# Attention with a top-100 threshold: the count of scores above it moves from GpSimd to VectorE

## The chip, the cores and the metric

One core of one Trainium2 chip runs the whole model in one launch. The metric is the device time of that launch in microseconds; the times given are medians of several executions, and one further execution was taken with the profiler.

## The reference

An audio tower in float32 on 16 clips of 250 frames (16 batches of 250 tokens, 192 channels): a token stage (Fourier power, mel filters, logarithm), then two layers, each an attention and a mixture of experts, each with a layer normalisation ahead of it and a residual behind it. The change is in the attention of the first layer:

```python
attn = jnp.einsum('bhnd,bhmd->bhnm', q, k) * SCALE          # 12 heads of 16 channels
kth = jax.lax.top_k(attn, TOPK)[0][..., -1:]                # TOPK = 100 of 250 keys
attn = jnp.where(attn >= kth, attn, -jnp.inf)
attn = jax.nn.softmax(attn, axis=-1)
out = jnp.einsum('bhnm,bhmd->bhnd', attn, v)
```

So each of 16 x 12 x 250 rows of 250 scores needs its exact 100th largest value.

## The kernel before, in words

The kernel is written engine by engine: TensorE, VectorE, ScalarE and GpSimd each have their own instruction stream, and semaphores tie them together. The order of the work is written out by hand. The attention works in units of four heads of one batch, that is, eight tiles of 125 rows x 250 keys; there are 48 units (`UNITS`). Time is cut into slots (`periods`, L130; each engine's `a_period` is one slot). In each slot every engine works on several units of different age: TensorE makes the scores of the newest, the thresholds of three are stepped, the last but one is ranked, the oldest is finished. A slot has four parts, s = 0 to 3, one for each head of the oldest unit. Six slots in the middle stand in a loop of six trips on each engine (`Fori` in `periods`, L135); the slots ahead of it and behind it are written out. The loops over batches of the later stages are built by `batches` (L101, its `Fori` at L105).

How a row's 100th value is found: a first guess from the maximum and the mean of the row (`a_start`, L1195), then three corrections (`a_steps`, L1229). For each, ScalarE counts how many scores lie on either side of the threshold (`a_count`, L953; a Sign with an accumulator, eight instructions of 125x250, L967) and VectorE steps the threshold by interpolation. With the last threshold GpSimd (`a_above`, L450) makes a mask of the scores at or above it (L461, eight instructions, bfloat16) and adds the mask's two halves (L466); VectorE sums the halves to a count (`number`, L1293), and from it has the rank that the 100th value has below the threshold. If for all rows of a unit it is within a window of 16, the short way holds (`a_top`, L1353): VectorE takes the masked scores away (L1362), finds the 16 largest that are left in two rounds of eight (L1367, L1371, L1375), picks the one of the right rank (L1380), and multiplies the exponentials by the comparison with it (L1389), which releases TensorE. Between these passes `a_top` places pieces of other work ("beside"): the stepping beside part 0, the guess for a new unit beside part 1, the ranking of the last but one beside part 2. If a row is outside the window, the flag `bad` is set (L1313). TensorE sums it over the partitions by a small matmul (`a_flag`, L609, L614) into bank 6, VectorE copies it (L1322), loads it into a register at the next slot's start and branches (`a_full`, L1324, L1333); the body behind the branch is a full search, 13 rounds written out in a loop over eight tiles. A small memset (`carry`, L1134) stands ahead of the next piece of work in several places, so that a wait is at the memset.

GpSimd's stream in a slot is `a_above`, then `a_pad` (L430): it spreads q into a padded copy for the scores (L441). TensorE's slot (`a_period`, L665) in part s: transposes of the probabilities of the part before (L624), released by L1389; in every third slot, at s = 3, the output projection of a finished batch (L658, into bank 7); the new scores (L604); q and k of the next unit; the products with v (L638), which wait for ScalarE's copy (L977); at the end of part 3 the flag. ScalarE's slot (L992) in part s: exponentials (L985), from s = 1 on a count, the copy of the transposed probabilities (L977), the copy of the scores (L950), at s = 2 q and k (L932). Every third slot of VectorE also divides (L1394), adds the residual (L1159) and takes the statistics.

Of the kernel before, what the change touches and what calls it, by code (L numbers as in the profile page):

```python
# [15 lines left out]
ALU = mybir.AluOpType  # L16
# [84 lines left out]
def batches(eng, body):  # L101

    body(0, 0, True, False)
    body(1, 1, False, False)
    with eng.Fori(2, B - 2, 2) as i:  # L105
        body(i, 0, False, False)
        body(i + 1, 1, False, False)
    body(B - 2, 0, False, False)
    body(B - 1, 1, False, True)
# [20 lines left out]
def periods(eng, body):  # L130

    for b in (0, 1):
        for g in range(3):
            body(b, g, b)
    with eng.Fori(2, B - 2, 2) as i:  # L135
# [15 lines left out]
def build(nc, d, out):  # L151
    with ExitStack() as ctx:
# [85 lines left out]
        halfsum = own([P, UT * N // 4], late).bitcast(mybir.dt.bfloat16).rearrange("p (t n) -> p t n", t=UT)  # L238
        way = own([P, UT], late)
        off = own([P, 3, UT], late)  # L240
        picked = own([P, 2, 16], late)
# [100 lines left out]
        mk_set, halfsum_set = sem("mk_set"), sem("halfsum_set")  # L342
# [69 lines left out]
        def _(pool):  # L412
# [17 lines left out]
            def a_pad(u):  # L430

                n = u[3]
                pool.wait_ge(qk_set, n + 1)
                ge(pool, halfsum_set, n - 4)
                ge(pool, s_ps, UH * (n - 1))
                if isinstance(n, int) and n == 0:
                    pool.wait_ge(pads_set, 1)
                pool.tensor_tensor(carrier[0:1, 1:2], carrier[0:1, 2:3], carrier[0:1, 2:3], ALU.add)
                for s in range(UH):
                    r = 32 * s  # L440
                    ins = pool.tensor_copy(qz[r:r + 32, qk_slot(u), s, :], qk[r:r + 32, qk_slot(u), 0, 0:N])  # L441
                ins.then_inc(qz_set, 1)

            a_pad(unit(0, 0, 0, 0))

            def carry():

                pool.tensor_tensor(carrier[0:1, 3:4], carrier[0:1, 2:3], carrier[0:1, 2:3], ALU.add)  # L448

            def a_above(u):  # L450

                n, ub = u[3:]
                m = n_par(u)
                padded = n + 5
                pool.wait_ge(qz_set, min(padded, UNITS) if isinstance(n, int) else padded)
                pool.wait_ge(step_set, n + 3)
                ge(pool, p_set, UH * (n - 1))
                ge(pool, halfsum_set, n)
                carry()
                for t in range(UT):  # L460
                    ins = pool.tensor_scalar(mk[:, m, t, :], s_sb[:, ub, t, 0:N],  # L461
                                             thr[:, (m + 4) % 2, 3, t:t + 1], None, ALU.is_ge)
                ins.then_inc(mk_set, 1)
                pool.wait_ge(mk_set, n + 1)
                ge(pool, bad_set, n)
                pool.tensor_tensor(halfsum, mk[:, m, :, 0:N // 2], mk[:, m, :, N // 2:N],  # L466
                                   ALU.add).then_inc(halfsum_set, 1)

            def a_period(b, g, p):
                if unit(b, g, p, 4):  # L470
                    a_above(unit(b, g, p, 4))
                if unit(b, g, p, -1):
                    a_pad(unit(b, g, p, -1))

# [46 lines left out]
        def _(pe):  # L521
# [87 lines left out]
            def a_flag(n):  # L609

                pe.wait_ge(bad_set, n + 1)
                ge(pe, bad_read, n)

                pe.matmul(bank[6][0:1, 2 * N:2 * N + 1], bad[:], ones_col[0:P, :],  # L614
                          start=True, stop=True).then_inc(bad_ps, 1)

            def a_pt(u, s):
# [47 lines left out]
            def a_period(b, g, p):  # L665
                new, after, old, last = (unit(b, g, p, k) for k in (0, -1, 5, 6))
                for s in range(UH):

                    was = (old, s - 1) if s else (last, UH - 1)
                    if was[0]:  # L670
                        a_pt(*was)
                    if g == 2 and s == 3 and has(b - 2):
                        a_proj(b - 2)
                    if new:
                        a_scores(new, s)
                    if s == 1 and after:
                        a_qk(after)
                    if g == 1 and s == 1 and has(b + 1):
                        ge(pe, v_set, b)
                        x_transpose(0, b + 1, 1 - p)  # L680
                    if was[0]:
                        a_pv(*was)
                    if g == 2 and s == 0 and has(b):
                        a_v(b, p)
                    if g == 2 and s == 1 and has(b - 2):
                        read = 3 * b + 2 - 4
                        pe.wait_ge(bad_read, min(read, UNITS) if isinstance(b, int) else read)
                        o_transpose(0, b - 2, bank[6])
                    if s == 3 and unit(b, g, p, 4):
                        a_flag(3 * b + g - 4)  # L690

            periods(pe, a_period)
            a_pt(unit(B + 1, 1, 1, 5), UH - 1)
            a_pv(unit(B + 1, 1, 1, 5), UH - 1)
            pe.wait_ge(bad_read, UNITS)
            o_transpose(0, B - 1, bank[6])
            a_proj(B - 1)


# [423 lines left out]
        def _(dv):  # L1123
# [162 lines left out]
            def a_rank(u):  # L1286
# [3 lines left out]
                m = n_par(u)  # L1290
                mid = (WINDOW - 1) / 2.0

                def number():  # L1293
                    dv.wait_ge(halfsum_set, n + 1)
                    carry(6)
                    short.mark(dv.tensor_reduce(above, halfsum, AX.X, ALU.add))

                def ranks():
                    short.wait()
# [16 lines left out]
                return number, ranks, squares, farthest, outside  # L1316

            def a_flag(u):

                n = u[3]  # L1320
                dv.wait_ge(bad_ps, n + 1)
                dv.tensor_copy(badi[:], bank[6][0:1, 2 * N:2 * N + 1]).then_inc(bad_read, 1)  # L1322

            def a_full(u):  # L1324

# [7 lines left out]
                with dv.If_ne(flag, 0):  # L1333
                    with dv.Fori(0, UT) as t:
                        full.start()
                        full.link(dv.tensor_copy(work[:, 0, :], s_sb[:, ub, bass.ds(t, 1), 0:N]))
                        for r in range(ROUNDS):
                            full.link(dv.max(m8[:], work[:, 0, :]))
                            if r < ROUNDS - 1:
                                full.link(dv.match_replace(work[:, 0, :], m8[:], work[:, 0, :], -BIG))  # L1340

                        at = (TOPK - 1) % 8
                        full.link(dv.tensor_scalar(mk[:, m, bass.ds(t, 1), :].rearrange("p o n -> p (o n)"),
# [72 lines left out]
            def a_period(b, g, p):  # L1416
# [6 lines left out]
                rank_of = a_rank(last) if last else idle  # L1423
                if old:
                    a_full(old)
                sides()
                a_top(old, 0, (move, spans, ratios, widths, stepped))
                if g == 2 and has(b - 2):
                    divide(0, b - 2, bank[5], pv_ps, 12 * (b - 1))
                a_top(old, 1, start)  # L1430
                a_top(old, 2, rank_of)
                if g == 0 and has(b + 1):
                    normalise(0, b + 1, 1 - p)
                a_top(old, 3, idle)
# [267 lines left out]
```

## Time and profile before

| | us |
|---|---|
| median of 3 runs | 2836.16 |
| lowest, highest | 2834.51, 2839.56 |
| the profiled execution | 2835.78 |
| its span, first to last instruction | 2834.0 |

| engine | busy, us | share of the span | instructions |
|---|---|---|---|
| TensorE, matmuls | 2251.7 | 79% | 11650 |
| TensorE, weight loads | 1893.4 | 67% | 11650 |
| VectorE | 1809.2 | 64% | 6540 |
| ScalarE | 1347.3 | 48% | 3978 |
| GpSimd | 742.2 | 26% | 929 |

The shares are averages over stages with different limits: the token stage ends near 110 us, the attention of the first layer near 1450 us, and the mixtures of experts and the second attention follow. In the rows an engine's idle time just ahead of an instruction is shown with what ended it; "issue" means that nothing in the profile was waited for, which holds for a semaphore of GpSimd that had been given a moment before, for loads into registers and for branches. PE is TensorE, PEld its weight loads, DVE is VectorE, ACT is ScalarE, POOL is GpSimd.

### The profile page before, as it was taken

To read this page: it belongs to the slowest core of one execution; us is meant where nothing else is said; L and a number is where in the kernel's file an instruction comes from. 1 tells how busy PE (TensorE), PEld (TensorE's weight loads), DVE (VectorE), ACT (ScalarE), POOL (GpSimd) and SP (SyncE) were. 2 spreads that over 40 slices of the span, in tenths; PEclk is the share of its full clock that TensorE was granted. 3 is DMA by queue.
4 is the path that set the end of the run, shared out by engine and by line. 5 is a ranking of instruction groups with operands and counts; after the bars stand their busy time and mean duration, and the time that the engine had idled before them with its cause. 6 is when DMAs were issued, how large, how long until landed. Compare 5 with 4: busy or idle time off the path is not lost. (4 is left out here: it accounts for less than half of the span.)

```text
span 2834.0 us, 41038 instructions
## 1 busy us (share of the span) xinstructions
PE 2251.7 (79%) x11650; PEld 1893.4 (67%) x11650; DVE 1809.2 (64%) x6540; ACT 1347.3 (48%) x3978; POOL 742.2 (26%) x929
## 2 busy tenths in 40 slices
PE   7656676666666666666469999999999899999999
PEld 3446565556556555655457777777888678888888
DVE  3378888888888878898756666664444333433333
ACT  1587687776767767777322232321111122222222
POOL 0144344343444534443402212210000011111110
PEclk9877676776767666776559999999999899999999
DMA  4000000000000000000020000000000000000000
GB/s 107 1 1 1 2 1 1 1 1 1 1 1 1 1 1 1 1 1 1 1 68 1 1 0 0 0 1 1 0 0 0 1 4 7 6 6 6 6 6 9
DMA packets 8941, 17.45 MB, mean 6 GB/s; under 512 B 1910, under 2 KB 7772, under 8 KB 8284
## 3 DMA queue, kind: packets, MB, share of 16 engines
q1 hardware_dynamic: 5920, 12.28, 1.6%
q10 hardware_dynamic: 2848, 3.46, 0.4%
q14 instruction: 137, 1.12, 0.1%
q8 instruction: 36, 0.59, 0.1%
HBM read 12.27 MB, written 3.07 MB: 5 GB/s over the span
## 5 line engine op out<-in xcount | busy, mean ns | idle before, releaser
L967 ACT ACTIVATE late<-arena,late 125x250 bf16<-125x250 f32 x1152 | 562.9, 498 | 133.6 <-DVE late L1282 133.6
L624 PE MATMUL bank<-w_ident,late 125*125 125x125 f32 x768 | 200.6, 406 | 388.2 <-DVE late L1389 387.5
L624 PEld LDWEIGHTS bank<-w_ident,late 125*125 125x125 f32 x768 | 153.9, 281 | 407.4 <-DVE late L1389 404.9
L1511 DVE TENSOR_TENSOR pair<-pair,arena 128x500 f32<-128x500 f32 x192 | 172.7, 905 | 354.8 <-PE bank L758 297.8
L461 POOL TENSOR_SCALAR pair<-arena,late 125x250 bf16<-125x250 f32 x384 | 370.1, 978 | 0.0
L638 PEld LDWEIGHTS bank<-vaug,late 125*125 125x125 f32 x1536 | 265.1, 251 | 99.4 <-ACT late L977 85.1
L604 PE MATMUL bank<-late 128*125 128x251 f32 x768 | 296.5, 529 | 21.5 <-POOL late L441 18.1
L638 PE MATMUL bank<-vaug,late 125*125 125x17 f32 x1536 | 253.6, 302 | 58.1 <-ACT late L977 58.0
L758 PE MATMUL bank<-late,pair 128*125 128x192 f32 x1536 | 274.8, 332 | 0.0
L758 PEld LDWEIGHTS bank<-late,pair 128*125 128x125 f32 x1536 | 246.6, 187 | 30.5 <-issue 21.9
L1062 ACT ACTIVATE pair<-bank 128x500 f32<-128x500 f32 x192 | 104.0, 585 | 293.6 <-PE bank L736 282.4
L604 PEld LDWEIGHTS bank<-late 128*125 128x125 f32 x768 | 195.1, 278 | 50.5 <-POOL late L441 20.3
L967 ACT ACTIVATION_READ_ACCUMULATOR late<-arena,late 125x1 f32 x1152 | 225.4, 196 | 0.0
L1389 DVE SCALAR_TENSOR_TENSOR late<-arena,late 125x250 f32<-125x250 f32 x384 | 199.3, 559 | 0.0
L1057 ACT ACTIVATE arena<-bank,w_b_bg 128x250 f32<-128x250 f32 x192 | 82.0, 468 | 233.1 <-PE bank L736 219.5
L728 PE MATMUL bank<-xT,late 128*128 128x250 f32 x768 | 181.7, 380 | 0.0
L1489 DVE SCALAR_TENSOR_TENSOR arena<-arena 128x250 f32<-128x250 f32 x192 | 85.5, 445 | 147.2 <-ACT arena L1057 125.0
L985 ACT ACTIVATE late<-arena,late 125x250 f32<-125x250 f32 x384 | 173.1, 504 | 10.7 <-issue 10.6
L448 POOL TENSOR_TENSOR carrier<-carrier 1x1 f32<-1x1 f32 x48 | 11.6, 241 | 620.6 <-DVE late L1282 611.3
L977 ACT COPY late<-bank 125x500 f32<-125x500 f32 x192 | 108.8, 566 | 131.8 <-PE bank L624 131.8
L950 ACT COPY arena<-bank 125x502 f32<-125x502 f32 x192 | 110.1, 575 | 107.3 <-PE bank L604 102.7
L758 PE MATMUL bank<-w_b_d,pair 128*125 128x192 f32 x768 | 152.9, 339 | 9.7 <-DVE pair L1499 9.7
(173 smaller groups left out, 4786.1 us busy)
## 6 DMA issues: line engine op xcount, KB each, us to landing
out_h<-osb ACTq DMA_DIRECT2D x16, 187.5 KB
late<-in_d SPq DMA_DIRECT2D x1, 2304.0 KB, 13.6
arena<-in_frames SPq DMA_DIRECT2D x1, 1562.5 KB
late<-in_d SPq DMA_DIRECT2D x1, 1536.0 KB, 6.6
w_b_d<-in_b_d SPq DMA_DIRECT2D x1, 1152.0 KB
w_a_qk<-in_a_qk SPq DMA_DIRECT2D x1, 768.0 KB
w_b_g<-in_b_g SPq DMA_DIRECT2D x1, 768.0 KB
w_b_u<-in_b_u SPq DMA_DIRECT2D x1, 768.0 KB
```

The costliest lines, as they stand in the source:

```text
L461: ins = pool.tensor_scalar(mk[:, m, t, :], s_sb[:, ub, t, 0:N], thr[:, (m + 4) % 2, 3, t:t + 1], None, ALU.is_ge)
L604: ins = pe.matmul(bank[2 + s % 2][0:P, half * (N + 1):(half + 1) * (N + 1)], qz[:, qk_slot(u), s, half * P:half * P + P], qk[:, qk_slot(u) ...
L624: ins = pe.transpose(bank[4][0:P, kh * N + half * P:kh * N + half * P + P], p_sb[:, s % 2, half, kh * P:kh * P + P], ident[0:P, 0:P])
L638: ins = pe.matmul(bank[5][0:P, at:at + VW], pT[:, s % 2, kh, half * P:half * P + P], vaug[:, p, kh, UH * g + s, :], start=kh == 0, stop=kh ...
L728: pe.matmul(bank[UP[slot % 4]][:, i * N:(i + 1) * N], whole[i][:, at:at + 128], xT[:, p, 0, :], start=i == 0, stop=False, skip_group_check ...
L758: ins = pe.matmul(D[0:P, half * C:(half + 1) * C], hid[:, s % 2, i, half * P:half * P + P], wd, start=(m == 1 and s == 0 and i == 0 and ha ...
L950: sc.copy(s_sb[:, ub, 2 * s:2 * s + 2, :].rearrange("p t n -> p (t n)"), bank[2 + s % 2][0:P, 0:2 * (N + 1)]).then_inc(s_set, 1)
L967: ins = sc.activation(junk[:, t, :], s_sb[:, ub, t, 0:N], ACT.Sign, bias=thr[:, (n_par(u) + k + 1) % 2, k, t:t + 1], scale=-1.0, accum_out ...
L977: sc.copy(pT[:, s % 2, :, :].rearrange("p g n -> p (g n)"), bank[4][0:P, 0:2 * N]).then_inc(pt_set, 1)
L985: ins = sc.activation(e_sb[:, s, half, :], s_sb[:, ub, t, 0:N], ACT.Exp, bias=nmx[:, ub, t:t + 1], scale=float(DH) ** -0.5)
L1389: ins = dv.scalar_tensor_tensor(p_sb[:, s % 2, half, :], s_sb[:, ub, t, 0:N], kth[:, s % 2, half:half + 1], e_sb[:, s, half, :], ALU.is_ge ...
L1511: dv.tensor_tensor(hid[:, s % 2, :, :], gl[:, s % 2, :, :], c, ALU.mult).then_inc(hid_set[1], 1)
```

## The change

GpSimd's `a_above` is gone with its two semaphores and the half sums. VectorE compares the scores with the threshold itself and has the comparison add up its result (`accum_out`); these eight instructions, two at a time, and the rank stand beside part 1. The new unit's maxima and guess move from part 1 to part 2, where they share the places with the rest of the ranking. TensorE's flag goes into bank 7 and is sent in part 3 behind the transposes (and the projection, where there is one) and ahead of the scores, with a wait for the residual that read bank 7. The wait for the flag's copy ahead of the output's transposes goes ahead of the projection. The full search behind the branch is a loop over 12 of its rounds and one round more. The loops of `batches` and `periods` are built with `hint_back_edge=True`, which puts an announcement of the closing jump at the head of each trip, on all four engines.

```diff
@@ batches, periods
-    with eng.Fori(2, B - 2, 2) as i:
+    with eng.bass.Fori(2, B - 2, 2, engines=bass.OrderedEngineSet([eng.engine]), hint_back_edge=True) as i:
@@ GpSimd
                 pool.wait_ge(qk_set, n + 1)
-                ge(pool, halfsum_set, n - 4)
                 ge(pool, s_ps, UH * (n - 1))
...
-            def carry():
-
-                pool.tensor_tensor(carrier[0:1, 3:4], carrier[0:1, 2:3], carrier[0:1, 2:3], ALU.add)
-
-            def a_above(u):
...
-                pool.wait_ge(qz_set, min(padded, UNITS) if isinstance(n, int) else padded)
-                pool.wait_ge(step_set, n + 3)
-                ge(pool, p_set, UH * (n - 1))
-                ge(pool, halfsum_set, n)
-                carry()
-                for t in range(UT):
-                    ins = pool.tensor_scalar(mk[:, m, t, :], s_sb[:, ub, t, 0:N],
-                                             thr[:, (m + 4) % 2, 3, t:t + 1], None, ALU.is_ge)
-                ins.then_inc(mk_set, 1)
-                pool.wait_ge(mk_set, n + 1)
-                ge(pool, bad_set, n)
-                pool.tensor_tensor(halfsum, mk[:, m, :, 0:N // 2], mk[:, m, :, N // 2:N],
-                                   ALU.add).then_inc(halfsum_set, 1)
...
             def a_period(b, g, p):
-                if unit(b, g, p, 4):
-                    a_above(unit(b, g, p, 4))
@@ TensorE
-                pe.matmul(bank[6][0:1, 2 * N:2 * N + 1], bad[:], ones_col[0:P, :],
+                pe.matmul(bank[7][0:1, 2 * C:2 * C + 1], bad[:], ones_col[0:P, :],
                           start=True, stop=True).then_inc(bad_ps, 1)
...
                     if g == 2 and s == 3 and has(b - 2):
+                        read = 3 * b + 2 - 4
+                        pe.wait_ge(bad_read, min(read, UNITS) if isinstance(b, int) else read)
                         a_proj(b - 2)
+                    if s == 3 and unit(b, g, p, 4):
+                        ge(pe, h_set["A"], b - 2)
+                        a_flag(3 * b + g - 4)
                     if new:
                         a_scores(new, s)
...
                     if g == 2 and s == 1 and has(b - 2):
-                        read = 3 * b + 2 - 4
-                        pe.wait_ge(bad_read, min(read, UNITS) if isinstance(b, int) else read)
                         o_transpose(0, b - 2, bank[6])
-                    if s == 3 and unit(b, g, p, 4):
-                        a_flag(3 * b + g - 4)
@@ VectorE
-                def number():
-                    dv.wait_ge(halfsum_set, n + 1)
-                    carry(6)
-                    short.mark(dv.tensor_reduce(above, halfsum, AX.X, ALU.add))
+                def numbers(two):
+                    if two == 0:
+                        dv.wait_ge(step_set, n + 3)
+                        carry(6)
+                    for t in (2 * two, 2 * two + 1):
+                        short.mark(dv.tensor_scalar(mk[:, m, t, :], s_sb[:, ub, t, 0:N],
+                                                    thr[:, (m + 4) % 2, 3, t:t + 1], None, ALU.is_ge, ALU.add,
+                                                    accum_out=above[:, t:t + 1]))
...
-                dv.tensor_copy(badi[:], bank[6][0:1, 2 * N:2 * N + 1]).then_inc(bad_read, 1)
+                dv.tensor_copy(badi[:], bank[7][0:1, 2 * C:2 * C + 1]).then_inc(bad_read, 1)
...
-                        for r in range(ROUNDS):
+                        with dv.Fori(0, ROUNDS - 1):
+                            full.start()
                             full.link(dv.max(m8[:], work[:, 0, :]))
-                            if r < ROUNDS - 1:
-                                full.link(dv.match_replace(work[:, 0, :], m8[:], work[:, 0, :], -BIG))
+                            full.link(dv.match_replace(work[:, 0, :], m8[:], work[:, 0, :], -BIG))
+                        full.start()
+                        full.link(dv.max(m8[:], work[:, 0, :]))
...
-                a_top(old, 1, start)
-                a_top(old, 2, rank_of)
+                a_top(old, 1, (count[0], count[1], count[2], count[3], ranks))
+                maxima, distance, guess, bounds, started = start
...
+                a_top(old, 2, (squares_and_maxima, farthest_and_distance, outside_and_guess, bounds, started))
```

## Rows read from the trace of the kernel before

**Rows 1.** Busy time by stage: stretch, its length, each engine (instructions), granted clock, DMA.
```profile
350.00:1250.00 900.00, 602.59 (x2712) 528.47 (x2713) 770.61 (x3211) 670.18 (x2266) 393.35 (x499) 0.70 0.00 1
```
**Rows 2.** Waits of VectorE, 105 to 1450 us: us in total, times, longest.
```profile
DVE late L1296 <- issue: 83.6, 34, 5.9
DVE carrier L1134 <- issue: 59.9, 52, 3.4
DVE badi L1322 <- PE bank L614: 37.7, 32, 2.7
```
**Rows 3.** Timeline of VectorE, one slot: start, duration, instruction, [idle before <- releaser].
```profile
699.41 0.67 DVE L1362 SCALAR_TENSOR_TENSOR late<-pair,arena 125x500 f32<-125x500 bf16 x1
...
703.07 0.23 DVE L1380 SCALAR_TENSOR_TENSOR late<-w_iota,late 125x16 f32<-125x16 f32 x1
...
703.38 0.08 DVE L1380 DVE_READ_ACCUMULATOR late<-w_iota,late 125x1 f32 x1
...
703.48 0.86 DVE L1389 SCALAR_TENSOR_TENSOR late<-arena,late 125x250 f32<-125x250 f32 x2
704.26 0.95 DVE L1362 SCALAR_TENSOR_TENSOR late<-pair,arena 125x500 f32<-125x500 bf16 x1
...
713.73 1.19 DVE L1296 TENSOR_REDUCE late<-late 125x8 f32<-125x1000 bf16 x1 [1.76 <-issue]
...
714.84 0.73 DVE L1367 MAX8 late<-late 125x8 f32<-125x250 f32 x2
...
723.00 0.14 DVE L1322 CAST badi<-bank 1x1 int32<-1x1 f32 x1 [0.66 <-PE bank L614]
...
723.89 0.06 DVE L1134 MEMSET carrier<- 1x1 f32 x1 [0.61 <-issue]
```
**Rows 4.** Groups of VectorE, 105 to 1450 us: count | busy us, mean ns | idle before.
```profile
L1389 DVE SCALAR_TENSOR_TENSOR late<-arena,late 125x250 f32<-125x250 f32 x384 | 199.3, 559 | 0.0
...
L1362 DVE SCALAR_TENSOR_TENSOR late<-pair,arena 125x500 f32<-125x500 bf16 x192 | 140.0, 729 | 0.5 <-issue 0.5
L1205 DVE TENSOR_REDUCE late<-arena 125x8 f32<-125x2000 f32 x47 | 104.6, 2226 | 0.0
...
L1296 DVE TENSOR_REDUCE late<-late 125x8 f32<-125x1000 bf16 x48 | 57.0, 1188 | 83.6 <-issue 83.6
```
**Rows 5.** Groups of GpSimd, 105 to 1450 us.
```profile
L461 POOL TENSOR_SCALAR pair<-arena,late 125x250 bf16<-125x250 f32 x384 | 370.1, 978 | 0.0
L466 POOL TENSOR_TENSOR late<-pair 125x1000 bf16<-125x1000 bf16 x48 | 95.1, 1980 | 4.0
L441 POOL COPY late<-late 32x250 f32<-32x250 f32 x184 | 77.2, 419 | 5.7
```
**Rows 6.** Timeline of VectorE: the guess in one slot, L1389 in the next.
```profile
710.23 0.15 DVE L1224 SCALAR_TENSOR_TENSOR late<-late 125x8 f32<-125x8 f32 x1
...
735.94 2.47 DVE L1389 SCALAR_TENSOR_TENSOR late<-arena,late 125x250 f32<-125x250 f32 x2
```
**Rows 7.** Timeline of TensorE: transposes of the last part; a projection in a third slot.
```profile
718.47 1.20 PE L624 MATMUL bank<-w_ident,late 125*125 125x125 f32 x4 [3.69 <-DVE late L1389]
...
909.71 1.94 PE L527 MATMUL bank<-w_a_p,oT 128*125 128x192 f32 x8
```
**Rows 8.** Timeline of VectorE around the first closing jump of the slot loop.
```profile
343.58 0.06 DVE L1134 MEMSET carrier<- 1x1 f32 x1 [3.15 <-issue]
345.95 0.06 DVE L1134 MEMSET carrier<- 1x1 f32 x1 [2.32 <-issue]
```
**Rows 9.** ScalarE: start of the third count; groups of count and exponential, 105 to 1450 us.
```profile
715.92 0.51 ACT L967 ACTIVATE late<-arena,late 125x250 bf16<-125x250 f32 x1
...
L967 ACT ACTIVATE late<-arena,late 125x250 bf16<-125x250 f32 x1152 | 562.9, 498 | 133.6 <-DVE late L1282 133.6
...
L985 ACT ACTIVATE late<-arena,late 125x250 f32<-125x250 f32 x384 | 173.1, 504 | 10.7 <-issue 10.6
```

More of the change, by code:

```diff
@@ L134, in periods @@
             body(b, g, b)
-    with eng.Fori(2, B - 2, 2) as i:
+    with eng.bass.Fori(2, B - 2, 2, engines=bass.OrderedEngineSet([eng.engine]), hint_back_edge=True) as i:
         for p in (0, 1):
@@ L237, in build @@
         above = own([P, UT], late)
-        halfsum = own([P, UT * N // 4], late).bitcast(mybir.dt.bfloat16).rearrange("p (t n) -> p t n", t=UT)
         way = own([P, UT], late)
@@ L341, in build @@
         qz_set, pads_set = sem("qz_set"), sem("pads_set")
-        mk_set, halfsum_set = sem("mk_set"), sem("halfsum_set")
         gelu_set = sem("gelu_set")
@@ L444, in _ @@
             a_pad(unit(0, 0, 0, 0))
-            def carry():
-                pool.tensor_tensor(carrier[0:1, 3:4], carrier[0:1, 2:3], carrier[0:1, 2:3], ALU.add)
-            def a_above(u):
-                n, ub = u[3:]
-                m = n_par(u)
-                padded = n + 5
-                pool.wait_ge(qz_set, min(padded, UNITS) if isinstance(n, int) else padded)
-                pool.wait_ge(step_set, n + 3)
-                ge(pool, p_set, UH * (n - 1))
-                ge(pool, halfsum_set, n)
-                carry()
-                for t in range(UT):
-                    ins = pool.tensor_scalar(mk[:, m, t, :], s_sb[:, ub, t, 0:N],
-                                             thr[:, (m + 4) % 2, 3, t:t + 1], None, ALU.is_ge)
-                ins.then_inc(mk_set, 1)
-                pool.wait_ge(mk_set, n + 1)
-                ge(pool, bad_set, n)
-                pool.tensor_tensor(halfsum, mk[:, m, :, 0:N // 2], mk[:, m, :, N // 2:N],
-                                   ALU.add).then_inc(halfsum_set, 1)
             def a_period(b, g, p):
-                if unit(b, g, p, 4):
-                    a_above(unit(b, g, p, 4))
                 if unit(b, g, p, -1):
@@ L694, in _ @@
             a_pv(unit(B + 1, 1, 1, 5), UH - 1)
+            o_transpose(0, B - 1, bank[6])
             pe.wait_ge(bad_read, UNITS)
-            o_transpose(0, B - 1, bank[6])
             a_proj(B - 1)
@@ L1314, in outside @@
                                      ALU.is_ge).then_inc(bad_set, 1)
-                return number, ranks, squares, farthest, outside
+                return [lambda two=two: numbers(two) for two in range(4)], (ranks, squares, farthest, outside)
             def a_flag(u):
@@ L1422, in a_period @@
                 start = a_start(new) if new else idle
-                rank_of = a_rank(last) if last else idle
+                count, (ranks, squares, farthest, outside) = a_rank(last) if last else (idle, idle[:4])
                 if old:
@@ L1429, in a_period, with squares_and_maxima, farthest_and_distance, outside_and_guess @@
                     divide(0, b - 2, bank[5], pv_ps, 12 * (b - 1))
-                a_top(old, 1, start)
-                a_top(old, 2, rank_of)
+                a_top(old, 1, (count[0], count[1], count[2], count[3], ranks))
+                maxima, distance, guess, bounds, started = start
+                def squares_and_maxima():
+                    squares()
+                    maxima()
+                def farthest_and_distance():
+                    farthest()
+                    distance()
+                def outside_and_guess():
+                    outside()
+                    guess()
+                a_top(old, 2, (squares_and_maxima, farthest_and_distance, outside_and_guess, bounds, started))
                 if g == 0 and has(b + 1):
```

## The prediction

> **What bounds the kernel now.** I read the busy time by stage first, then who waits for whom on VectorE, then the timeline of single slots. The table of stages [rows 1] is to show which engine is nearest to full where the change works: in the middle of the attention VectorE is busy for 770.6 of 900 us, ScalarE for 670.2, TensorE for 602.6.
>
> The list of VectorE's waits [rows 2] shows what its idle time is: 83.6 us ahead of the sum of GpSimd's counts (L1296), 59.9 us at the small memset (L1134) that opens a slot, 37.7 us for TensorE's flag (L1322). In the timeline of one slot [rows 3] little else is left: the holes are 1.76 us ahead of L1296, 0.66 us ahead of the flag's copy, 0.61 us behind the branch on the flag, and elsewhere one instruction follows the other. A slot takes some 25 us, and there are 48 with a unit to rank. So VectorE's own chain sets the length of a slot, and what is taken off it should come off the end, one for one, until another engine's chain is as long.
>
> **The change, part by part.** Durations are from the profiled execution: 2835.78 us, with a span of 2834.0 and so 1.8 around it; that is 0.4 us under the median of 2836.16, so the sum can be set against either.
>
> *The count moves.* Added on VectorE in each of 48 slots: eight comparisons of 125x250 that add up what they write, each with a read of the accumulator. The trace before has no such pair of this size. The nearest is the pick (L1380), which does it over 16 elements: its first main instruction starts at 703.07, the second one's read at 703.38, and a read starts as the next main does, so a pair takes 0.155 us [rows 3]. From 16 to 250 elements I take the slope of the two reductions, 2226 ns for 2000 elements and 1188 for 1000 [rows 4], 1.04 ns an element: 0.155 + 234 x 0.00104 = 0.398 us. 48 x 8 x 0.398 = +152.8 us. From below: two elements a step give 0.155 + 0.122 = 0.277, or 106.4 us. From above: two steps an element give 0.642, or 246.5 us; between, the same pair as ScalarE does it, 498 ns [rows 9], or 191.2 us. I take 0.398: MAX8 over 250 elements, a step an element too, has two in 0.73 us [rows 3]. Removed: the sum over the halves, which holds the engine from 713.73 to 714.84 [rows 3], 48 x 1.11 = -53.3 us. Net +99.5.
>
> *The wait for GpSimd goes.* GpSimd needs 8 x 0.978 us for its comparisons and 1.98 for the addition [rows 5] and starts when the thresholds are stepped, so VectorE waits. That is 83.6 us [rows 2], all of it on the chain. The new wait is for VectorE's own step of the same slot, which is over 1 us old by then: nothing. Behind GpSimd's comparisons only the padding (L441) was queued; it is released by ScalarE's copy of q as before and lies off VectorE's chain. SP's and the DMA queues are not touched.
>
> *GpSimd's disturbance goes.* VectorE's passes with two inputs are stretched while GpSimd runs: the pair of L1389 at 735.94 takes 2.47 us beside the addition, against 0.86 at 703.48; L1362 takes 0.95 against 0.67 [rows 3, 6]. Over the stage L1389 is busy for 199.3 us and 192 undisturbed pairs would take 165.1; L1362 for 140.0 against 192 x 0.67 = 128.6 [rows 4]: together 45.6. The padding stays, and by its share of GpSimd's busy time (77 of 542 us [rows 5]) some 6.5 us with it. So -39. Nothing new disturbs: a comparison has one input.
>
> *The flag goes ahead of the scores.* Now it comes behind scores and products and VectorE's copy waits for it until 723.00, 0.66 us after the last pass [rows 3]. Sent right behind the transposes that begin at 718.47 and take 1.20 [rows 7] it is there near 719.8, 2.5 us ahead of need. What raises it (L1313) is written ahead of the pass that releases those transposes, so TensorE's wait adds nothing; the scores queue behind one more small matmul, where TensorE has had 3.69 us of idle [rows 7]. In every third slot the projection stands ahead, 1.94 us [rows 7], and 0.6 us of the lead is left. The new wait on the residual (bank 7) is for one that ended a slot or more before. Were that cover gone, the loss would be today's, at most 37.7. I count -37.7.
>
> *Closing jumps and the short body.* At the first of the five closing jumps of VectorE's slot loop there is a hole of 3.15 us, then one of 2.32 behind the branch on the flag [rows 8]; the others are alike, the longest 3.4 [rows 2]. Without a jump the first stretch takes some 0.3. So 5 x 2.85 = -14, if the announcement works; if not, nothing. The rest of L1134's 59.9 us, 44, is the flag's load and branch: 48 x 0.61 = 29.3 is the floor, and the other 15 are long skips, five of them behind the jumps. With the repeats folded into an inner loop the skip is short; I count -11 and leave 4. The announcement is one more sequencer instruction a trip on each engine, beside the register steps and semaphores that stand between passes already without a hole: nothing on the chain, and uncovered one such step in each of six trips.
>
> *Moved.* The maxima and the first guess go one unit later, from beside the second mask to beside the third. ScalarE's count of the new guesses waits for them: third rival.
>
> Sum: +99.5 - 83.6 - 39 - 37.7 - 14 - 11 = -85.8. **2835.8 - 85.8 = 2750 us.** Later stages begin earlier by as much and stay as they are. I give this 0.62, and its own range is 2730 to 2770. A measurement of this kernel tells some 0.2%, 5.7 us, from no change.
>
> **The rivals.**
> (1) *The jumps cannot be hastened.* The holes at the jumps and behind them stay, so 14 + 11 come back: **2775**. For it: the five holes are nearly equal, as a fixed fetch would make them. Against it: the announcement stands some 160 us ahead of its jump, and the skip is shorter in any case. Chance 0.15. The Trainium skill, "Runtime: NRT & Kernel Launch", section "Instruction fetch mechanics", says that prefetch is purely sequential and that a taken branch beyond the two blocks at hand waits for a fetch; by it alone this case would be the likely one. The trace agrees as to the stall (3.15 us at a jump) and has no announced jump to show.
>
> (2) *The comparison costs two steps an element*, because it writes and adds. Place: the eight pairs of each unit. Price 0.642 us, a net of +193.2 in place of +99.5: **2844**, slower. It decides from 0.62 us a pair on (0.398 + 85.8/384). For it: L1380's 16 elements are too few to tell a rate. Against it: on ScalarE a comparison with accumulator, 498 ns, costs no more than a plain pass, 504 [rows 9]. Chance 0.10, with 0.04 of it so near the threshold that nothing is seen.
>
> (3) *ScalarE's chain takes over.* Its third count starts at 715.92, takes eight times 0.5 and is over 4 us ahead of the slot's end at 723.9 [rows 9, 3]; what starts it came at 710.23 [rows 6], 10.8 us after the first mask at 699.41. Now that comes a unit later: 4.85 to the second mask, some 7.2 for the second unit (4.0 and 3.2 for the counts), 6.1 more to the guess, 18.2 us. With 4.0 for the count it is 22.2, and VectorE asks at some 23.9: 1.7 us are left. From there on each microsecond that the count is later costs as much in every slot; at 2.6 us half of the gain is lost, 0.9 x 48 = 43 us: **2793**. For it: the lead falls from 4 to 1.7. Against it: ScalarE's other work of the slot fits in the 18 us ahead. Chance 0.08.
>
> (4) *The comparison runs at two elements a step*: 46 us better, **2704**. Against it: no row shows that rate for an instruction with an accumulator. Chance 0.05. The Trainium skill, "SBUF — State Buffer", section "Who interferes with whom", keeps tensor_scalar with an accumulator out of the modes that use the second port; by it this case falls away. No run here shows it.
>
> **How the numbers follow.** Faster: 0.62 + 0.15 + 0.08 + 0.05 = 0.90; same 0.04 and slower 0.06 from rival 2. The range runs from 2718 to 2793: it takes in the forecast, rivals 1 and 3 and ScalarE's price of a pair (+38, 2788), and leaves out rivals 2 and 4 and the tails, some 0.2.
>
> **What would show it.** Right: no comparisons or additions on GpSimd; 384 new pairs on VectorE at 0.40 us from start to start; no wait at the flag's copy; undisturbed pairs of L1389 at 0.86; a hole under 1 us at the closing jump; slots of some 24 us. Wrong: holes of 3 us at each jump still (rival 1), 0.6 us a pair (rival 2), or VectorE waiting for ScalarE's signs as it opens a slot (rival 3). Were the pass of L1389 still stretched with GpSimd nearly idle, the cause I gave it would be wrong.

## The result, and the profile after

The changed kernel takes **2755.07 us** (median of 4 runs, 2753.54 to 2760.03), the kernel before 2836.65 beside it: a ratio of 0.9715, 95% interval 0.9698 to 0.9732, 81.6 us less. The profiled execution took 2760.03, the highest of its four, with a span of 2758.2. VectorE's last flag copy of the attention is at 1340.9 us, before at 1421.3: 80.4 us earlier. What follows it takes 1417.3 us instead of 1412.7. So the gain was made in the slots of the attention.

Busy time of the changed kernel in the stretch of [rows 1], in the same columns (PE, PEld, DVE, ACT, POOL):

```profile
350.00:1250.00 900.00, 650.08 (x2875) 555.57 (x2876) 853.38 (x3945) 708.71 (x2406) 58.51 (x172) 0.71 0.00 1
```

VectorE is now busy for 853 of 900 us, with three engines below it. Its waits, to be laid beside [rows 2] (L1107 is the small memset, before L1134):

```profile
DVE carrier L1107 <- issue: 47.1, 52, 3.3
DVE side L1228 <- issue: 35.5, 4, 10.5
```

The wait for GpSimd's sum (83.6) and that for the flag (37.7) are gone from the list. The 35.5 us are four waits at the stage's start, 31.3 before: the first of the 83.6 us, 5.95 long, stood in that start, and where VectorE waited 3.76 us behind it, it now waits 8.81. So some 4 of the 83.6 us were not won. The groups of VectorE, for [rows 4]; L1368 is the final pass (L1389 before), L1341 the mask (L1362), L1271 the new comparison and its read, L1299 the flag's copy, whose wait is now 0.3:

```profile
L1368 DVE SCALAR_TENSOR_TENSOR late<-arena,late 125x250 f32<-125x250 f32 x384 | 165.5, 472 | 2.2 <-DVE late L1359 1.9 <-issue 0.4
L1271 DVE TENSOR_SCALAR_CACHE_REDUCE pair<-arena,late 125x250 bf16<-125x250 f32 x384 | 163.8, 464 | 0.0
...
L1341 DVE SCALAR_TENSOR_TENSOR late<-pair,arena 125x500 f32<-125x500 bf16 x192 | 128.7, 670 | 0.5 <-issue 0.5
...
L1359 DVE SCALAR_TENSOR_TENSOR late<-w_iota,late 125x16 f32<-125x16 f32 x384 | 74.0, 229 | 0.0
...
L1271 DVE DVE_READ_ACCUMULATOR pair<-arena,late 125x1 f32 x384 | 31.3, 82 | 0.0
...
L1299 DVE CAST badi<-bank 1x1 int32<-1x1 f32 x48 | 6.7, 140 | 0.3
```

Both passes with two inputs are as short as they were undisturbed in [rows 3]: 165.5 against 199.3 us, 128.7 against 140.0. The timeline of VectorE shows the price of a comparison, the flag's copy, and the jump (start, duration, instruction, idle before):

```profile
332.02 0.06 DVE L1107 MEMSET carrier<- 1x1 f32 x1 [0.98 <-issue]
333.13 0.06 DVE L1107 MEMSET carrier<- 1x1 f32 x1 [1.04 <-issue]
...
722.53 0.47 DVE L1271 TENSOR_SCALAR_CACHE_REDUCE pair<-arena,late 125x250 bf16<-125x250 f32 x1
...
722.92 0.47 DVE L1271 TENSOR_SCALAR_CACHE_REDUCE pair<-arena,late 125x250 bf16<-125x250 f32 x1
723.32 0.08 DVE L1271 DVE_READ_ACCUMULATOR pair<-arena,late 125x1 f32 x1
723.32 0.73 DVE L1346 MAX8 late<-late 125x8 f32<-125x250 f32 x2
...
739.68 0.87 DVE L1368 SCALAR_TENSOR_TENSOR late<-arena,late 125x250 f32<-125x250 f32 x2
740.47 0.14 DVE L1299 CAST badi<-bank 1x1 int32<-1x1 f32 x1
740.66 0.06 DVE L1107 MEMSET carrier<- 1x1 f32 x1
741.52 0.06 DVE L1107 MEMSET carrier<- 1x1 f32 x1 [0.80 <-issue]
...
1099.34 0.06 DVE L1107 MEMSET carrier<- 1x1 f32 x1 [0.23 <-issue]
1102.67 0.06 DVE L1107 MEMSET carrier<- 1x1 f32 x1 [3.26 <-issue]
```

Two comparisons run from 722.53 to 723.32, so a pair takes 0.395 us. The flag's copy starts while the last pass drains, with no wait. The first closing jump costs a hole of 0.98 us, before 3.15 [rows 8]. But the hole behind the branch on the flag is 0.80 us in a plain slot, before 0.61 [rows 3], and 3.26 us once, where the loop ends. TensorE in that slot, for [rows 7]:

```profile
736.10 1.20 PE L596 MATMUL bank<-w_ident,late 125*125 125x125 f32 x4 [3.65 <-DVE late L1368]
737.23 0.19 PE L586 MATMUL bank<-ones_col,late 125*1 125x1 f32 x2
737.35 2.04 PE L576 MATMUL bank<-late 128*125 128x251 f32 x4
739.81 1.86 PE L610 MATMUL bank<-vaug,late 125*125 125x17 f32 x8 [0.42 <-ACT late L950]
```

The flag (L586) is there at 737.4, three microseconds ahead of VectorE. The products (L610) end at 741.67; behind them, in its old place, it would come over a microsecond late. ScalarE, for [rows 9], now waits at its counts for VectorE's guess (L1197) and step (L1255):

```profile
ACT late L940 <- DVE late L1197: 69.7, 44, 3.2
...
ACT late L940 <- DVE late L1255: 58.7, 32, 4.8
```

### The profile page after: what moved, and what is told of

The parts are those of the page before. It is cut to its first block and busy times, and to the rows that moved or that the text cites. A ratio compares the mean times of both kernels' runs of the same rounds, so it can differ in the third digit from the quotient of the medians.

```text
span 2758.2 us, 41131 instructions
## 1 busy us (share of the span) xinstructions
PE 2267.4 (82%) x11650; PEld 1885.9 (68%) x11650; DVE 1860.7 (67%) x7260; ACT 1343.5 (49%) x3978; POOL 257.2 (9%) x449
## 5 line engine op out<-in xcount | busy, mean ns | idle before, releaser
L940 ACT ACTIVATE late<-arena,late 125x250 bf16<-125x250 f32 x1152 | 562.5, 492 | 128.4 <-DVE late L1197 69.7
L610 PEld LDWEIGHTS bank<-vaug,late 125*125 125x125 f32 x1536 | 256.6, 247 | 123.7 <-ACT late L950 115.3
L610 PE MATMUL bank<-vaug,late 125*125 125x17 f32 x1536 | 255.6, 303 | 68.9 <-ACT late L950 68.8
L576 PEld LDWEIGHTS bank<-late 128*125 128x125 f32 x768 | 185.2, 266 | 52.4 <-POOL late L438 24.2
L940 ACT ACTIVATION_READ_ACCUMULATOR late<-arena,late 125x1 f32 x1152 | 218.4, 190 | 0.0
L1368 DVE SCALAR_TENSOR_TENSOR late<-arena,late 125x250 f32<-125x250 f32 x384 | 165.5, 472 | 2.2 <-DVE late L1359 1.9
L1271 DVE TENSOR_SCALAR_CACHE_REDUCE pair<-arena,late 125x250 bf16<-125x250 f32 x384 | 163.8, 464 | 0.0
L701 PEld LDWEIGHTS bank<-xT,late 128*128 128x128 f32 x768 | 143.0, 193 | 13.0
L1350 DVE MATCH_REPLACE8 late<-late 125x250 f32<-125x250 f32 x384 | 151.6, 402 | 0.0
```

The source lines that it names most:

```text
L576: ins = pe.matmul(bank[2 + s % 2][0:P, half * (N + 1):(half + 1) * (N + 1)], qz[:, qk_slot(u), s, half * P:half * P + P], qk[:, qk_slot(u) ...
L610: ins = pe.matmul(bank[5][0:P, at:at + VW], pT[:, s % 2, kh, half * P:half * P + P], vaug[:, p, kh, UH * g + s, :], start=kh == 0, stop=kh ...
L701: pe.matmul(bank[UP[slot % 4]][:, i * N:(i + 1) * N], whole[i][:, at:at + 128], xT[:, p, 0, :], start=i == 0, stop=False, skip_group_check ...
L940: ins = sc.activation(junk[:, t, :], s_sb[:, ub, t, 0:N], ACT.Sign, bias=thr[:, (n_par(u) + k + 1) % 2, k, t:t + 1], scale=-1.0, accum_out ...
L1271: short.mark(dv.tensor_scalar(mk[:, m, t, :], s_sb[:, ub, t, 0:N], thr[:, (m + 4) % 2, 3, t:t + 1], None, ALU.is_ge, ALU.add, accum_out=ab ...
L1350: top.mark(dv.match_replace(work[:, half, :], m16[:, half, 0:8], work[:, half, :], -BIG))
```

## The experiments

Each differs from the changed kernel by the edit shown, unless it says that it is built on the kernel before. The kernel before, run beside each, had medians of 2836.3 (e1 to e4), 2838.6 (e5 to e8) and 2836.3 us (e9, e10), beside the changed kernel above 2836.65; so a difference between medians of two of these groups is open by some 2 us.

**e7, each comparison made twice.** The second result goes to scratch and is not used.

```diff
                         short.mark(dv.tensor_scalar(mk[:, m, t, :], s_sb[:, ub, t, 0:N], ...
+                        short.mark(dv.tensor_scalar(again_mk[:, t, :], s_sb[:, ub, t, 0:N], ...
```

> The changed kernel with each comparison done twice, the second into space of its own that nobody reads. Theory (VectorE's chain alone sets the length of a slot): 48 x 8 more pairs at 0.395 us come off one for one, +152 us, 2905 to 2912 us. Rival (another engine's chain is nearly as long, so VectorE has slack in some slots): under +130 us. Second rival (the longer second part makes ScalarE's count late and VectorE waits for its signs as well): over +165 us.

2908.41 us (2907.43 to 2910.05), ratio 1.0244 (1.0228 to 1.0259). That is 153.3 more than the changed kernel, 0.399 us for each of 384 pairs: all of what is laid on VectorE's chain comes out at the end, as expected.

**e6, everything but the count** (on the kernel before: flag ahead, short body, announced loops; GpSimd still counts, and the guess stays beside part 1).

> The kernel before with everything of the change but the count: flag ahead of the scores in bank 7, short body, announced jumps; the count stays on GpSimd and the guess beside the second part. Theory (the parts add up on VectorE's chain): the wait for the flag goes, 38 us, jumps and branches give some 13, the announcements elsewhere take back 3: 2785 to 2792 us, and so the count's move is worth the other 30 to 37. Rival (the count's move is paid for in full by its 98 us and gives nothing): 2750 to 2765.

2780.71 us (2778.40 to 2784.72), ratio 0.9795 (0.978 to 0.981), 4.3 us below what was expected. VectorE's waits there:

```profile
DVE late L1297 <- issue: 83.6, 34, 5.9
DVE carrier L1135 <- issue: 48.1, 52, 3.5
```

The wait for GpSimd is untouched by the other parts, and the flag's is gone. So the count's move with the guess's, made last, is worth 2780.7 - 2755.1 = 25.6 us (22.7 by the two ratios), less than the 30 to 37 expected.

**e4, the flag back behind the products**, all else as changed.

```diff
-                    if s == 3 and unit(b, g, p, 4):
-                        ge(pe, h_set["A"], b - 2)
-                        a_flag(3 * b + g - 4)
                     if new:
                         a_scores(new, s)
...
                         o_transpose(0, b - 2, bank[6])
+                    if s == 3 and unit(b, g, p, 4):
+                        ge(pe, h_set["A"], b - 2)
+                        a_flag(3 * b + g - 4)
```

> The changed kernel with TensorE's flag sent at the end of the slot's last part again, behind scores and products. Theory (the products now wait for ScalarE's copy behind its third count, which the moved guess made later, so the old place has become dearer): VectorE waits 1.5 us or more at the flag's copy in nearly every slot, +55 to +80 us. Rival (the place is worth what it was): the 38 us of before come back, 0.8 us a slot on average. Second rival (VectorE is late enough by itself): nothing, within 5 us.

2837.76 us (11 runs, 2832.92 to 2839.23), ratio 1.0005 (0.9995 to 1.0014): the whole gain is gone, 82.7 us by the medians, a little over the theory's range and more than twice the rival's 38. The profiled run is the lowest of the eleven; its last flag copy comes 73.4 us later than in the changed kernel, which is the wait and little else. The wait on VectorE, then the slot on VectorE, TensorE and ScalarE:

```profile
DVE badi L1299 <- PE bank L586: 70.8, 45, 2.7
```
```profile
713.40 0.16 DVE L1197 SCALAR_TENSOR_TENSOR late<-late 125x8 f32<-125x8 f32 x1
...
717.73 0.87 DVE L1368 SCALAR_TENSOR_TENSOR late<-arena,late 125x250 f32<-125x250 f32 x2 [0.31 <-DVE late L1359]
720.13 0.15 DVE L1299 CAST badi<-bank 1x1 int32<-1x1 f32 x1 [1.53 <-PE bank L586]
```
```profile
718.11 1.86 PE L610 MATMUL bank<-vaug,late 125*125 125x17 f32 x8 [0.84 <-ACT late L950]
719.90 0.19 PE L586 MATMUL bank<-ones_col,late 125*1 125x1 f32 x2
```
```profile
713.59 0.50 ACT L940 ACTIVATE late<-arena,late 125x250 bf16<-125x250 f32 x1 [1.56 <-DVE late L1197]
...
717.50 0.55 ACT L950 COPY late<-bank 125x500 f32<-125x500 f32 x1
```

Read it as one chain: the guess ends at 713.56, ScalarE's eight counts wait for it and run to 717.50, then it copies the probabilities, TensorE's products follow at 718.11, and the flag behind them at 719.90. VectorE was ready at 718.60. In the kernel before the flag's wait was 37.7 in 32 slots [rows 2]; by this chain the guess, moved beside part 2 to make room for the count, is what lengthened it. No run moves the guess without the count, so how much of it is the move and how much the longer parts ahead of it is not shown.

**e9, the count's move alone**, on the kernel before (with the guess beside part 2; flag behind, nothing announced, long body), and **e10, the flag's move alone**, on the kernel before.

> The kernel before with the count's move alone (with the guess moved beside part 2, as in the change): the flag stays behind the products, no loop is announced, the body behind the branch stays long. Theory: the parts do not add. With the guess beside part 2 ScalarE's third count ends with VectorE's last pass instead of ahead of it, so the products and the flag behind them come later, and VectorE waits some 70 to 80 us for the flag, as in the run with the flag behind (70.3), in place of 37.7. So 2836 + 98 - 84 - 45 + 33 to 42 plus some longer skips: 2838 to 2853, no faster than the kernel before, and perhaps slower. Rival: the parts add as the prediction summed them; 2836 + 99.5 - 83.6 - 39 to 45 = 2807 to 2813, and the wait for the flag stays near 38 us.

> The kernel before with the flag's move alone: the count stays on GpSimd, no loop is announced, the body behind the branch stays long. By the sum of the prediction the wait of 37.7 us goes: 2836 - 38 = 2798. Theory: from 2790 to 2800, since the run with everything but the count came to 2780.7 and its announcements and short body are worth some 13; the wait for GpSimd stays near 84 us. Rival: VectorE, not held by the flag, comes to GpSimd's sum earlier and waits there for what it saved: 2825 to 2836, with a wait for GpSimd of 110 us or more.

e9: 2850.82 us (2849.64 to 2852.57), ratio 1.0052 (1.004 to 1.0065). **The count's move without the others makes the kernel slower**, by 14.6 us. Its wait for the flag:

```profile
DVE badi L1299 <- PE bank L586: 76.4, 45, 2.7
```

It has grown by 38.7. With +98.4 for the pairs less the old sum, -83.6, and -46 for the two passes (L1366 here has 164.5 us, L1339 128.5) that makes +7.2. The waits at the stage's start add 3.4 (34.7 against 31.3) and the holes at the small memset 1.4; the spans give +14.1, and some 2 us are open. e10: 2788.48 us (2786.47 to 2790.46), ratio 0.9832 (0.9818 to 0.9845), 47.8 us less, 1.5 below what was expected; its wait for GpSimd is 83.7 as before, so the rival falls. The singles add to -33; together, with the short body and nothing announced (e2 below), it is -76.7.

**e5, GpSimd kept busy.** In each slot it makes eight comparisons and the addition again, on weights that do not change and into scratch that nobody counts with; VectorE waits for none of it (a load of a later stage waits until the scratch is free, and GpSimd's next padding stands behind it); its waits at the small memset and at the stage's start are 47.3 and 34.5 us, 47.1 and 35.5 in the changed kernel.

```diff
+                pool.wait_ge(step_set, n + 3)
...
+                for t in range(UT):
+                    ins = pool.tensor_scalar(idle_mk[:, t, :], still[:, 0:N], w["iota"][:, 1:2], None, ALU.is_ge)
+                ins.then_inc(idle_set, 1)
+                pool.wait_ge(idle_set, n + 1)
+                pool.tensor_tensor(idle_half, idle_mk[:, :, 0:N // 2], idle_mk[:, :, N // 2:N],
+                                   ALU.add).then_inc(idle_half_set, 1)
```

> The changed kernel, with GpSimd made to do again eight comparisons of 125x250 and the addition in each slot, started by the same step of the thresholds, but on a weight that lies still, into space of their own; nobody waits for the result within the attention. Theory (GpSimd's work itself stretches VectorE's passes with two inputs): the means of these passes go back from 472 to some 560 ns and from 670 to some 730, +35 to +50 us. Rival (the passes were long for another reason, as the order of the work): they stay at 472 and 670 and the time within 5 us.

2866.81 us (2862.61 to 2868.22), ratio 1.0094 (1.0078 to 1.0109): 111.7 more than the changed kernel, over twice what was expected. Groups of VectorE in e5, from 105 to 1500 us:

```profile
L1394 DVE SCALAR_TENSOR_TENSOR late<-arena,late 125x250 f32<-125x250 f32 x384 | 224.9, 625 | 2.3 <-DVE late L1385 1.9 <-issue 0.4
L1297 DVE TENSOR_SCALAR_CACHE_REDUCE pair<-arena,late 125x250 bf16<-125x250 f32 x384 | 162.8, 459 | 0.0
...
L1367 DVE SCALAR_TENSOR_TENSOR late<-pair,arena 125x500 f32<-125x500 bf16 x192 | 135.2, 704 | 0.5 <-issue 0.5
L1385 DVE SCALAR_TENSOR_TENSOR late<-w_iota,late 125x16 f32<-125x16 f32 x384 | 110.6, 324 | 0.0
...
L1303 DVE TENSOR_SCALAR late<-late 125x8 f32<-125x8 f32 x48 | 13.7, 286 | 0.0
```

Against the changed kernel the final pass costs 59.4 us more, the mask 6.5, and the pick (L1385, L1359 there) 36.6: 102.5 of the 111.7. The pick, two inputs and 16 elements, went from 229 to 324 ns, and I had not reckoned with it. In the kernel before it was not stretched (225 ns), and both passes together lost 45 us, not 66: the same work of GpSimd falls beside other passes of VectorE, and why it costs more there stays open. The comparison, one input, took 459 ns beside GpSimd and 464 without it. The Trainium skill, "SBUF — State Buffer", section "Who interferes with whom", says that an instruction of VectorE with two inputs contends with a GpSimd instruction that reads, while one with a single input outside the two-port modes does not; this run agrees for these passes. Two small passes with one input and no accumulator are not spared: the first of the ranking (L1303, L1277 in the changed kernel) went from 166 to 286 ns and the second (L1304, L1278) from 163 to 242, 9.5 us in all.

**e1, VectorE's slot loop not announced; e2, no loop announced at all; e3, the body behind the branch long again, loops announced.**

```diff
 e1, slot loop:  -  ... hint_back_edge=True) as i:
                 +  ... hint_back_edge=eng.engine != mybir.EngineType.DVE) as i:
 e2, both loops: -  with eng.bass.Fori(2, B - 2, 2, ..., hint_back_edge=True) as i:
                 +  with eng.Fori(2, B - 2, 2) as i:
 e3:             -  with dv.Fori(0, ROUNDS - 1):
                 +  for r in range(ROUNDS):
```

> The changed kernel, but VectorE's slot loop does not announce its closing jump. Theory (the announcement takes the fetch off the jump, and charges some 0.2 us for every branch taken inside the loop): the hole at VectorE's closing jump goes from 0.96 to some 3.1 us and the one behind the next branch from 1.04 to some 2.3, five times each, +17 us; the holes behind the branch on the flag in the other slots of the loop go from 0.8 to 0.85 back to some 0.61 to 0.64, 31 times, -6; the 3.26 us hole after the last trip goes, -2.6; in all +8 us against the changed kernel. Rival (it was the shorter body or where the code falls, not the announcement): the holes at the jump stay below 1.2 us and the time is within 2 us of the changed kernel.

> The changed kernel with no announcement on any engine in any loop. Theory (only VectorE's jumps in the attention lie on the chain that sets the end): the same as with VectorE's slot loop alone unannounced, within 2 us, though ScalarE's jumps in the attention again show some 2.4 us. Rival (the announcements on ScalarE, TensorE and GpSimd or in the later loops matter as well): over 4 us away from that run, on either side.

> The changed kernel with the full search behind the rare branch written out in 13 rounds again, jumps announced. Theory (a short skip spares the fetch behind the branch): the holes behind the branch on the flag grow by 0.3 us in about a third of the slots, +3 to +8 us. Rival (the length of the skipped body is of no account once the jump is announced): the holes stay at 0.8 to 1.05 us and the time within 2 us.

e1: 2762.86 us (2760.74 to 2763.28), ratio 0.9739 (0.9726 to 0.9753), 7.8 above the changed kernel. e2: 2759.61 (2757.92 to 2760.38), 0.9726 (0.9713 to 0.9739), 4.5 above; it is 3.3 below e1, which the theory had within 2. e3: 2757.94 (2757.49 to 2761.94), 0.9725 (0.9712 to 0.9738). The intervals of the ratios part none of the three from the changed kernel. In the profiles the stretch behind the last flag copy takes 1417.9 us in e1 and 1414.9 in e2, so the 3.3 lie there. Whether they are the price of the announcements in the later loops is not shown, as e6 has 1414.5 with all loops announced. The timeline of e1 at the first closing jump and in the next slot:

```profile
330.05 0.06 DVE L1107 MEMSET carrier<- 1x1 f32 x1 [3.10 <-issue]
330.91 0.06 DVE L1107 MEMSET carrier<- 1x1 f32 x1 [0.81 <-issue]
...
355.78 0.06 DVE L1107 MEMSET carrier<- 1x1 f32 x1 [0.96 <-issue]
```

The jump stalls as before, but behind it the branch costs 0.81, not 2.32 [rows 8]: that was the short body's doing, and it needs no announcement. I summed the 47 holes at that memset that are not at a closing jump: 44.0 us before (long, not announced), 32.9 in e1 (short, not announced), 42.2 in the changed kernel (short, announced), 42.0 in e3 (long, announced). So the short body is worth 11.0 us without announcement and nothing with it, as e3's rival had it. The branch instruction itself, in a listing by its line (smallest, median and largest duration in ns), in the changed kernel inside the loop, then behind it, then in e1 inside the loop:

```profile
L1310 DVEq COMPARE_BRANCH  x7: 123/131/134, 357.3 to 510.9; - x7
...
L1310 DVEq COMPARE_BRANCH  x10: 56/56/75, 1126.8 to 1341.5; - x10
```
```profile
L1310 DVEq COMPARE_BRANCH  x7: 56/56/67, 355.1 to 510.3; - x7
```

So while an announced jump is pending the branch on the flag takes longer, and so does what comes behind it. The jumps' holes fall by 11.2 us from e1 to the changed kernel and the others rise by 9.3: that is 1.9 us in the traces, not the 8 of e1's theory, whose term for the hole behind the jump (2.3 us expected, 0.81 measured) did not hold, although the medians came out 7.8 apart.

**e8, announced late.** Only VectorE's slot loop is announced, at the head of the last slot of a trip instead of the first; the other loops are as in e2. The loop's own code is left out here.

```diff
...
     for p in (0, 1):
         for g in range(3):
+            if (p, g) == (1, 2):
+                announce()
```

> The changed kernel, with an announcement on VectorE's slot loop alone, and that at the head of the last slot of a trip instead of at the head of the trip. Theory (a standing announcement charges each branch behind it some 0.2 us, and the announcements elsewhere cost some 3 us in the later stages): the hole at the jump is 1 us as with the early announcement, the holes behind the branch on the flag are 0.61 to 0.97 as without; 8 us under the kernel with none announced (2759.6), so 2750 to 2753 us, 3 to 5 under the changed kernel. Rival (announced so late it does not take effect): holes of 3 us at the jump, the time of none announced.

**2751.72 us** (2751.09 to 2752.35), ratio 0.9693 (0.968 to 0.9706): below both kernels, 3.4 under the change and 7.9 under e2; the intervals part it from e2, not from the change. In its timeline, the first jump, its branch, and the loop's end:

```profile
332.05 0.06 DVE L1128 MEMSET carrier<- 1x1 f32 x1 [0.93 <-issue]
332.94 0.06 DVE L1128 MEMSET carrier<- 1x1 f32 x1 [0.83 <-issue]
...
1097.13 0.06 DVE L1128 MEMSET carrier<- 1x1 f32 x1 [3.27 <-issue]
```

The jump is as short as with the early announcement. The other 47 holes sum to 36.6 us, 5.6 less than in the changed kernel, and all the holes together to 41.2, 7.8 less than in e2: as much as the medians differ. The branch itself takes 139 ns once in the seven slots listed, at 456.6 us, in the slot at whose head the announcement stands, and 56 to 68 in the others:

```profile
L1331 DVEq COMPARE_BRANCH  x7: 56/64/139, 356.8 to 509.1; - x7
```

## Why the prediction was right, and where it was not

2750 was forecast, 2755.1 measured. Term by term, from the traces:

| term | predicted | measured | from |
|---|---|---|---|
| pairs on VectorE | +152.8 | +151.7 | 384 x 0.395; e7 gives 0.399 |
| sum over the halves gone | -53.3 | -53.3 | no such group |
| wait for GpSimd | -83.6 | -83.6 | not in the list; 4.2 come back at the stage's start |
| disturbance | -39 | -45.1 | 199.3 to 165.5, 140.0 to 128.7 |
| wait for the flag | -37.7 | -37.4 | 0.3 is left |
| closing jumps | -14 | -11.1 | five holes: 15.9 to 4.8 |
| short body | -11 | -11.0 | 44.0 to 32.9 (e1) |
| the announcement on the chain | 0 | +9.3 | 32.9 to 42.2 |
| sum | -85.8 | -80.5 | last flag -80.4, medians -81.6 |

The sum agrees with the trace partly by luck. The wait for GpSimd was taken as "all of it on the chain", but 4.2 us of it came back at the stage's start (35.5 against 31.3); a term that was not forecast cancels that, some 4 us of the flag's copy, which now lies beside the tail of the last pass, 48 times 0.08.

**The count.** The slope from 16 to 250 elements held, and with it the sign of the case: rival 2 would have shown 0.64 us a pair, rival 4 0.28.

**The disturbance.** The cause is shown by e5. I had left 6 us for the padding, which still runs (71.6 us in 184 copies); these two passes show no trace of it. That was an estimate by GpSimd's busy time, and it was not needed.

**The step that failed** is "nothing on the chain" for the announcement. The trace before had no announced loop, and I took it for one more sequencer instruction. It costs 9.3 us: some 0.2 us at each branch on the flag inside the loop, and 3.26 instead of 0.96 where the loop ends. In the trace it gives back 11.2 and takes 9.3. With it the term of the short body fails too: the table's -11.0 and +9.3 are one order of the two edits, and in the other (e3) the announcement takes 2.0 off these holes with the long body (44.0 to 42.0), and the short body then nothing. Together jumps, body and announcement were forecast at -25 and measured at -12.8; the disturbance, 6 us better than forecast, made up half of that. By the medians the announcement is worth 4.5 (against e2) to 7.8 us (against e1). The traces of the changed kernel and of e1 differ by 0.7 in span, as the changed kernel's profiled run was the highest of its four; how much of the 7.8 is the announcement stays open within some 3 us. e8 against e2 is the cleaner pair, for a late announcement: 7.9 by the medians, 7.8 by the holes.

**The flag.** The size of the wait removed was right, the sentence on its loss was not: "at most 37.7" if the cover were gone. In the changed order the same place costs 70.8 us of wait and 82.7 in all. I had followed what the moved guess does to ScalarE's count only up to the next slot's opening (rival 3), not to ScalarE's copy, the products and the flag behind that count. The terms of the sum were therefore no independent prices: the count is worth -25.6 with the flag moved and +14.6 without. That the forecast held rests on the two edits coming together, which the prediction had not seen: that is luck. The other side is e10: -47.8 for the flag alone, of which the sum would have seen 37.7. Some 4 us more is the copy itself, and 2.3 the holes at the small memset (57.9).

**The rivals.** (1) By the Trainium skill, "Runtime: NRT & Kernel Launch", section "Instruction fetch mechanics", fetching ahead is sequential and a taken branch out of the window waits. The unannounced jumps of before and of e1 agree (3.15, 3.10); the announced one takes 0.98, and there the measurement decides. Without any announcement the kernel came to 2759.6, not 2775, because without an announcement the short body does earn its 11 us. (3) VectorE never waits for ScalarE's signs in the middle slots; ScalarE waits for VectorE, 69.7 and 58.7 us.

## What to carry to other kernels

When a piece of work moves, follow what it releases through every engine until it returns to the one that sets the time: here the guess, moved by one place, made a small matmul two engines further a dearer thing to wait for, and either edit must be priced with the other one made. Work taken off an idle engine can pay twice, by the wait that goes and by the passes that it no longer stretches, and the second is read by comparing the same pass with and without that neighbour. Announce a far jump in the last stretch ahead of it, not at the head of a long trip with other branches in it: here the first was worth 7.9 us against none, while for the second no gain was shown clear of the intervals.

## What the runs showed of the hardware that was not expected

- In a loop announced at its head, the branch on the flag took 123 to 134 ns between 357 and 511 us, in one not announced (e1) 56 to 67, and the hole around it in a plain slot was 0.80 against 0.60 us.
- Where the announced loop with the short body ends there is a hole of 3.25 to 3.57 us behind the next branch (the changed kernel, e4 to e8); with the long body (e3) it is 0.66 and without announcement (e1) 0.96. Why the body matters was not settled.
- GpSimd's comparisons and addition (e5) stretch even a pass of 16 elements with two inputs, by 95 ns on average, and one of 8 elements with a single input by 120 ns; the comparison of 250 elements with a single input and an accumulator stays as it was (459 and 464 ns).
